# Down products of a decoder layer in 16-bit pairs, with scales normalised by powers of two

**Trace summary.** One profiled execution on the slowest core, in us unless ns is written; L12 is line 12 of the kernel. 1 busy time (PEld: TensorE's weight loads), 2 busy tenths in 40 slices (PEclk: granted clock), 3 DMA queues, 4 the chain that ended last, 5 costly groups with the idle time before them and its releaser, 6 DMA issues.

```text
span 1896.1 us, 25592 instructions
## 1 busy us (share of the span) xinstructions
PE 1848.0 (97%) x8256; PEld 1153.1 (61%) x8256; DVE 1242.1 (66%) x2510; ACT 792.4 (42%) x1499; POOL 333.1 (18%) x310
## 2 busy tenths in 40 slices
PE   6999999999999999999999999999999999999999
PEld 5677666666666666665555555555555555555555
DVE  6878887778868798987555555555555555555543
ACT  4777666666757676672222222222222222222221
POOL 1422122211312133310111011101111111111100
PEclk9999999999999999999999999999999999999999
DMA  6777578565856578861111111111111111111102
GB/s 134 155 154 154 121 151 181 126 136 116 173 133 130 121 142 163 153 130 37 55 53 44 50 53 46 48 49 55 44 50 49 56 42 50 50 58 41 50 20 89
DMA packets 444802, 173.63 MB, mean 92 GB/s; under 512 B 366632, under 2 KB 419624, under 8 KB 444712
## 3 DMA queue, kind: packets, MB, share of 16 engines
q1 hardware_dynamic: 444712, 172.55, 40.2%
HBM read 79.44 MB, written 4.98 MB: 45 GB/s over the span
## 4 chain that ended last, share of the span: by engine, by line
PE 53%; DVE 0%; issue 0%; ACT 0%
PE bank L202 18%; PE bank L204 18%; PE bank L203 18%; PE bank L403 0%; DVE x L1536 0%; DVE act_buf L1521 0%; DVE inter_lo L1529 0%; ACT inter_hi L1474 0%
## 5 line engine op out<-in xcount | busy, mean ns | idle before, releaser
L1464 ACT ACTIVATE act_buf<-bank,row_now 128x512 f32<-128x512 f32 x128 | 87.9, 687 | 477.0 <-PE bank L204 477.0
L375 POOL TENSOR_TENSOR dq_w<-dq_turned,scale_cols 128x512 f32<-128x512 f16 x90 | 105.9, 1176 | 828.3 <-DMA dq_turned<-dq_codes 787.0
L1147 DVE SCALAR_TENSOR_TENSOR prob<-prob,rinv 128x512 f16<-128x512 f32 x272 | 236.4, 869 | 12.1 <-ACT prob L993 11.3
L985 ACT ACTIVATE prob<-bank,neg_max 128x512 f32<-128x512 f32 x272 | 186.6, 686 | 130.6 <-DVE neg_max L1153 125.7
L202 PE MATMUL bank<-wd_hi,inter_hi 128*128 128x512 f32 x512 | 224.6, 439 | 0.8 <-DVE x L1536 0.8
L993 ACT ACTIVATE prob<-prob,rinv 128x512 f16<-128x512 f32 x272 | 195.9, 720 | 60.8 <-DVE rinv L1142 57.8
L1521 DVE SCALAR_TENSOR_TENSOR act_buf<-bank,row_now,act_buf 128x512 f32<-128x512 f32 x128 | 96.0, 750 | 189.9 <-PE bank L204 189.9
L1474 ACT ACTIVATE inter_hi<-act_buf 128x512 fp32r<-128x512 f32 x128 | 80.9, 632 | 303.8 <-DVE act_buf L1521 303.8
L1153 DVE TENSOR_REDUCE neg_max<-bank 128x1 f32<-128x512 f32 x272 | 186.1, 684 | 31.7 <-PE bank L204 29.8
L204 PE MATMUL bank<-wd_hi,inter_lo 128*128 128x512 f32 x512 | 200.3, 391 | 0.0
L203 PE MATMUL bank<-wd_lo,inter_hi 128*128 128x512 f32 x512 | 198.9, 389 | 0.0
(11 more groups left out here) (178 smaller groups left out, 3696.7 us busy)
## 6 DMA issues: line engine op xcount, KB each, us to landing
scale_cols<-scales_T SPq DMA_DIRECT2D x96, 256.0 KB
wq_st<-in_L_attn_Wq_dram SPq DMA_DIRECT2D x64, 256.0 KB, 3.6
wo_st<-in_L_attn_Wo_dram SPq DMA_DIRECT2D x64, 256.0 KB, 3.2
x<-in_x_dram SPq DMA_DIRECT2D x16, 256.0 KB, 3.4
packed<-L_ffn_gate_W_packed_dram SPq DMA_DIRECT2D x16, 256.0 KB, 3.0
packed<-n_L_ffn_up_W_packed_dram SPq DMA_DIRECT2D x16, 256.0 KB, 3.1
packed<-L_ffn_down_W_packed_dram SPq DMA_DIRECT2D x16, 256.0 KB, 4.1
out_dram<-x SPq DMA_DIRECT2D x3, 1024.0 KB, 4.3
```

Of the source, the lines that this page charges most:

```text
L375: ins = pool.tensor_tensor(dq[2][n % 2], dq[1][n % 2], scale_cols[:, n % 3, :], ALU.mult)
L985: act.activation(prob[:, j % 2, :], ps_s[j % 2][:], ACT.Exp, bias=neg_max[:, p, j:j + 1], accum_out=rsum[:, p, j:j + 1]).then_inc(exp_made, 1)
L1147: dve.scalar_tensor_tensor(out=prob16[:, j, 1, :], in0=prob[:, j % 2, :], scalar=rinv14[:, h % 2, j:j + 1], in1=prob16[:, j, 0, :], op0=AL ...
L1464: act.activation(act_buf[n][:], product_banks(g, b, n)[0][:], ACT.Gelu_apprx_tanh, scale=row_now[:, gp, n, 0:1]).then_inc(gelu_made, 1)
```

**Starting point.**

| what | before |
|---|---|
| median of 3 runs (lowest to highest) | 1898.35 us (1898.05 to 1899.44) |
| profiled execution: its own time, and its span | 1897.9 us, 1896.1 us |
| mean granted TensorE clock | 0.998 of full speed |
| busy share: TensorE (PE) / VectorE (DVE) / ScalarE (ACT) / GpSimd (POOL) | 97% / 66% / 42% / 18% |
| longest waits of TensorE: one for the first layer norm; four for `q_lo` | 10.2 us; 5.9 us in all |
| loads of 256 KB, median time from issue to landing, by kind | 3.0 to 4.3 us |

**Task.**

```python
x = x + attn(layernorm(x))          # 16 heads, one key and value head; x is (4, 512, 512)
x = x + xattn(layernorm(x), ctx)    # cross attention
x = x + ffn(layernorm(x))

def ffn(x, ...):
    # 4-bit codes (two per byte), one scale per block of 32 along the last axis
    Wg = dequant_nvfp4(gate_W_packed, gate_scales)   # 4096 x 512
    Wu = dequant_nvfp4(up_W_packed, up_scales)       # 4096 x 512
    Wd = dequant_nvfp4(down_W_packed, down_scales)   # 512 x 4096
    gate = xt @ Wg.T
    up = xt @ Wu.T
    inter = gelu_tanh(gate) * up
    return inter @ Wd.T
```

**Patch.** The down product's operands, `wd` (the down weights) and `inter` (the elementwise result), become 16-bit pairs. So that they fit, `inter` is multiplied by a power of two made of the largest gate and up row scales, and `wd` by one made of the largest down scale; `add_down` multiplies the sum by the factor that undoes both. The largest scales are found in batch 0: each partition's own by VectorE, then stored to DRAM and loaded to all partitions, then reduced. The context tile `ctxT`, which had used the buffers of `wd0`, gets its own. The sign bits of the codes are made in the place of the codes, without a second buffer.

```diff
-        wd0 = keep("wd0_hi", [P, NCH, D], F32R), keep("wd0_lo", [P, NCH, D], F32R)
+        wd0 = keep("wd0_hi", [P, NCH, D], F16), keep("wd0_lo", [P, NCH, D], F16)
...
-            dve.tensor_scalar(b, a, 3, SIGN_BITS, ALU.logical_shift_left, ALU.bitwise_and).then_inc(dq_sign, 1)
-            dve.wait_ge(dq_sign, u + 1)
-
             if not (isinstance(g, int) and g == 0 and n < 2):
                 dve.wait_ge(codes_turned[n % 2], slot_uses(g, n, 2) * 16)
-            dve.scalar_tensor_tensor(out=codes, in0=a, scalar=CODE_BITS, in1=b, op0=ALU.bitwise_and,
+            dve.tensor_scalar(codes, a, 3, SIGN_BITS, ALU.logical_shift_left, ALU.bitwise_and).then_inc(dq_sign, 1)
+            dve.wait_ge(dq_sign, u + 1)
+            dve.scalar_tensor_tensor(out=codes, in0=a, scalar=CODE_BITS, in1=codes, op0=ALU.bitwise_and,
                                      op1=ALU.bitwise_or).then_inc(dq_bits, 1)
...
-            act.activation(weight_place(sets, k)[0], dq[2][n % 2], ACT.Copy).then_inc(w_hi_made, 1)
+            scale = 1.0 if k < 2 * NCH else down_factor[:]
+            act.activation(weight_place(sets, k)[0], dq[2][n % 2], ACT.Copy, scale=scale).then_inc(w_hi_made, 1)
...
-            hi = hi if k < 2 * NCH else f32(hi)
-            dve.tensor_tensor(lo, dq[2][n % 2], hi, ALU.subtract).then_inc(w_lo_made, 1)
+            if k < 2 * NCH:
+                ins = dve.tensor_tensor(lo, dq[2][n % 2], hi, ALU.subtract)
+            else:
+                ins = dve.scalar_tensor_tensor(out=lo, in0=dq[2][n % 2], scalar=down_factor[:], in1=hi, op0=ALU.mult,
+                                               op1=ALU.subtract)
+            ins.then_inc(w_lo_made, 1)
...
-            ctxT = wd0
+            ctxT = pair("ctxT", [P, CC, S])
...
+                        if j == 2 and s == 6 and first:
+                            sp.wait_ge(tops_made, 3)
+                            with nc.allow_non_contiguous_dma(reason="three columns, once"):
+                                sp.dma_start(tops_kept.rearrange("(p m) -> p m", m=3), tops[:]).then_inc(tops_stored, 16)
+                        if j == 0 and s == 7 and first:
+                            sp.wait_ge(tops_stored, 16)
+                            sp.wait_ge(scales_scaled, 3)
+                            sp.dma_start(tops_all.rearrange("p q m -> p (q m)"), tops_kept.partition_broadcast(P))\
+                              .then_inc(tops_loaded, 16)
...
+                def tops_of_down():
+                    dve.tensor_reduce(down_max[:, 0:1], scales_raw[2], AX.X, ALU.max)
+                    dve.tensor_reduce(down_max[:, 1:2], scales_raw[2], AX.X, ALU.min, negate=True).then_inc(tops_made, 1)
+
+                def tops_here():
+                    dve.wait_ge(tops_made, 1)
+                    dve.tensor_scalar(tops[:, 2:3], down_max[:, 0:1], down_max[:, 1:2], SMALLEST, ALU.max, ALU.max)\
+                       .then_inc(tops_made, 1)
+                    dve.wait_ge(tops_made, 2)
+                    dve.tensor_scalar(tops[:, 2:3].bitcast(I32), tops[:, 2:3].bitcast(I32), EXPONENT, None,
+                                      ALU.bitwise_and)
+                    dve.wait_ge(rows_prepared, 3)
+                    dve.tensor_reduce(tops[:, 0:2], row_max[:], AX.X, ALU.max).then_inc(tops_made, 1)
+
+                def factors():
+
+                    dve.wait_ge(tops_loaded, 16)
+                    dve.tensor_reduce(top[:], tops_all.rearrange("p q m -> p m q"), AX.X, ALU.max)\
+                       .then_inc(factors_made, 1)
+                    dve.wait_ge(factors_made, 1)
+                    dve.tensor_scalar(out_factor[:], top[:, 0:1], top[:, 1:2], None, ALU.mult).then_inc(factors_made, 1)
+                    dve.wait_ge(factors_made, 2)
+                    dve.reciprocal(inter_factor[:], out_factor[:])
+                    dve.reciprocal(down_factor[:], top[:, 2:3]).then_inc(factors_made, 1)
+                    dve.wait_ge(factors_made, 3)
+                    dve.tensor_scalar(inter_factor[:], inter_factor[:], 1.0 / 2048.0, None, ALU.mult)
+                    dve.tensor_scalar(down_factor[:], down_factor[:], 2048.0, None, ALU.mult)
+                    dve.tensor_scalar(out_factor[:], out_factor[:], top[:, 2:3], None, ALU.mult)\
+                       .then_inc(factors_made, 1)
+                    dve.wait_ge(factors_made, 4)
+                    dve.tensor_scalar(row_back[:, :, 1], row_back[:, :, 1], inter_factor[:], None, ALU.mult)\
+                       .then_inc(factors_made, 1)
...
+                        if s == 4 and j == 2 and first:
+                            tops_of_down()
+                        if s == 5 and j == 2 and first:
+                            tops_here()
+                        if s == 7 and j == 2 and first:
+                            factors()
...
-            wd = [wd0, pair("wd1", [P, NCH, D])]
-            inter = [pair(f"inter{n}", [P, NCH, S]) for n in range(2)]
+            wd = [wd0, pair16("wd1", [P, NCH, D])]
+            inter = [pair16(f"inter{n}", [P, NCH, S]) for n in range(2)]
...
-                    dve.tensor_tensor(i[1][:, n, :], act_buf[n][:], f32(i[0][:, n, :]), ALU.subtract)\
+                    dve.tensor_tensor(i[1][:, n, :], act_buf[n][:], i[0][:, n, :], ALU.subtract)\
                        .then_inc(in_lo_made, 1)
...
-                    dve.tensor_tensor(xt, bank_d[t % 2][:], xt, ALU.add).then_inc(down_added, 1)
+                    dve.scalar_tensor_tensor(out=xt, in0=bank_d[t % 2][:], scalar=out_factor[:], in1=xt, op0=ALU.mult,
+                                             op1=ALU.add).then_inc(down_added, 1)
```

More of the change, by code:

```diff
@@ L104, in decoder_layer @@
         row_back = keep("row_back", [P, F // P, 2])
+        tops = keep("tops", [P, 3])
+        down_max = keep("down_max", [P, 2])
+        tops_all = packed[:, 0, 0:3 * P].bitcast(F32).rearrange("p (q m) -> p q m", m=3)
+        top = keep("top", [P, 3])
+        inter_factor = keep("inter_factor", [P, 1])
+        down_factor = keep("down_factor", [P, 1])
+        out_factor = keep("out_factor", [P, 1])
+        tops_kept = nc.dram_tensor("tops_kept", (P * 3,), F32, kind="Internal").ap()
         row_now = keep("row_now", [P, 2, NCH, 2])
-        code_bits = keep("code_bits", [P, 2, 256], I32)
+        code_bits = keep("code_bits", [P, 256], I32)
         scales_T = nc.dram_tensor("scales_T", (3, P * 512), F32, kind="Internal").ap()
@@ L180, in decoder_layer @@
         rows_prepared = sem("rows_prepared")
+        tops_made = sem("tops_made")
+        tops_stored = sem("tops_stored")
+        tops_loaded = sem("tops_loaded")
+        factors_made = sem("factors_made")
         scales_scaled = sem("scales_scaled")
@@ L325, in unit_codes @@
             u, codes = unit_index(g, n), dq[0][n % 2]
-            a, b = code_bits[:, 0, :], code_bits[:, 1, :]
+            a = code_bits[:]
             if k < 2 * NCH:
@@ L727, in slot @@
                         if j == 1 and last and 0 <= s - 1 - UNIT0 < UNITS:
+                            if s - 1 == UNIT0:
+                                pool.wait_ge(factors_made, 5)
                             unit_weight(pool, hn_dq, 0, 0, s - 1 - UNIT0, ORDER[s - 1 - UNIT0])
@@ L1030, in slot @@
                         if j == 2 and last and 0 <= s - 1 - UNIT0 < UNITS:
+                            if s - 1 == UNIT0:
+                                act.wait_ge(factors_made, 5)
                             unit_hi(act, hn_dq, first_sets, 0, s - 1 - UNIT0, ORDER[s - 1 - UNIT0])
```

**Outcome.** Change in run time: -1.0%.

The kernel with the change takes 1878.7 us (median of 4 runs, 1877.54 to 1879.63); the kernel before, run beside it, 1898.2 us (4 runs, 1897.31 to 1899.44). The ratio is 0.9897, with a 95% interval of 0.9879 to 0.9914. The forecast was 1878 us, within 1875 to 1882.

A forecast was written before the change was run, and what follows sets the result against it. TensorE was taken to bound the feed-forward stage, never idling there. From 1898.35 us, 20.6 us were taken off for the down matmuls and 0.5 us added for a stall: 1878.3 us, 8 times in 10 within 1875 to 1882.

The forecast's parts named there:

- The bound: Feed-forward stage: TensorE sets the pace, busy 300.00 of 300 us, so a matmul's time is the stage's time.
- the longer addition on VectorE: Feed-forward stage: scaling in add_down adds some 0.06 us on VectorE, over 40% free; nothing reaches TensorE.
- The gain: Feed-forward down products: 1536 matmuls as 16-bit pairs take 13.4 ns less each, 20.6 us, nearly all on the path.
- The even split: Feed-forward half step: the 12 down matmuls share 2.75 us evenly, 0.2295 us each against 0.2161 in 16 bits.
- The term that was mis-sized: Batch 0: DRAM round trip issued about 5.5 us before VectorE waits, loads landing in 3 to 4 us; 0.5 us charged.
- The other half of that step: Batch 0: VectorE's added reductions and tiny steps, some 3 us over four heads, against 12.85 us free.
- The rival: Down products: the 13.4 ns belong to their place (two banks, emptied in turn), not type; 1901 us; chance of slower 0.02.

**Why the prediction was right, and where it was off.**

The forecast was 1878 us, 20.6 us won and 0.5 us lost; 1878.7 us was measured. The main cause was named rightly: TensorE sets the pace of the feed-forward part, and its down matmuls are shorter in 16-bit pairs than in fp32r. With only the types put back the half step of 24 gate and up and 12 down matmuls went from 7.77 us to 7.94 us, its value before the change, and the kernel took 1900.29 us, against 1897.25 us for the kernel before beside it. What in an fp32r matmul takes the longer time stays open.

- **The bound held.** TensorE was expected never to idle in the feed-forward part. It is busy 300.00 of 300 us there before and after, so each nanosecond of a matmul counts in full. That the longer addition on VectorE would not reach TensorE held but for one wait near the end, which went from 0.8 to 1.1 us.
- **The gain held, a little small.** The step of a down matmul was worked out as 229.5 ns, against 216.1 ns in 16 bits, times 1536 matmuls: 20.6 us. The mean durations that it quotes as agreeing say less: the three forms of the down matmul had 439, 391 and 389 ns, against 379 ns, and a mean duration is not a step. In the profiled runs the feed-forward part became 21.41 us shorter (1018.61 to 997.20). All 36 matmuls of a half step now pass in 7.77 us, 215.8 ns each. The Trainium skill, page "TensorE: Matmul & The Clock Gate", section "Wait — 56ns, not 53.3ns?", has N / 2.4 GHz plus about 2.5 ns from start to start, 215.7 ns for 512 columns; the trace agrees.
- **The price is not the same for each matmul.** The forecast shared the difference out evenly over the down matmuls. With half of them in fp32r, in two groups of three and no longer in one of twelve, 0.13 of the 0.17 us of a half step stayed, where an even split leaves 0.085. Within the twelve a step is 229.1 ns, within a group of three 235 ns. The even split gave the right sum, because all of the price went away together.
- **It is not the length of the load of the stationary operand.** That load takes 188 ns in fp32r and 98 ns in 16 bits, and an obvious reading is that the step follows it. With the types put back and 64 stationary columns in place of 128, which leaves out half of the down product, the load took 135 ns and the half step stayed, at 7.96 us. The Trainium skill, page "TensorE: Matmul & The Clock Gate", section "Weight-path perf modes — Fast Weight Load (FWL) and DoubleRow", has the fast load on for 128 weights of a type other than FP32 and about twice as fast; the ratio of 188 to 98 ns agrees. But the load, at 188 ns, is shorter than the step of 229.1 ns and runs beside the matmul ahead.
- **The term that was mis-sized is batch 0.** "I charge 0.5 us" for the round trip of the largest scales, since the load would be issued "about 5.5 us" before VectorE waits. The queue did come to that place 5.3 us before; but a transpose, which held the queue for 3.31 us (1.85 us at that place before the change), and a weight load stood ahead, whose time the forecast had put at nothing. The load was issued 1.3 us before, and landed 4.3 us after its issue. VectorE waited 3.00 us, TensorE 2.23 us behind it, and the attention part became 2.23 us longer. When VectorE took the scales two heads later, the attention part was back at 850.17 us (850.22 before the change) and the kernel took 1875.08 us. The other half of that step was right: the added work on VectorE, forecast at some 3 us and 3.8 us by the trace, fit into its free time.
- **The two misses cancel in part.** In the feed-forward part 0.8 us more was won, in the attention part 1.7 us more was lost. The two parts together give 21.41 - 2.23 = 19.2 us, and the medians differ by 19.5 us. The profiled spans differ by 20.7 us, since in the changed kernel's trace the first head came 1.55 us earlier, which nothing in the change explains. That the time landed 0.7 us from the forecast is in part luck.
- **The rival fell.** That the 13.4 ns belong to the down products' place, their two banks emptied in turn, and not to their type, would have left the half step at 7.94 us. Banks and order are the same after, and the step is that of gate and up.

**What to carry to other kernels.**

Where TensorE is never idle, work out the distance between two starts of a matmul in each type from the timeline, and multiply; some nanoseconds in each of 1536 matmuls were 1.1% of this kernel. Where products of two types alternate, change all of one type at once: with half of them changed, three quarters of the price stayed (0.13 of 0.17 us). A value that is made once through DRAM should be taken as late as its first use allows, since its load queues behind whatever the queue issues first (here 1.3 us of a lead of 5.3 us were left), and all later work of the engine that waits is late with it.

**What the runs showed of the hardware.**

- An fp32r matmul of 128 x 128 by 512 columns steps at 229.1 ns in a group of twelve, and at 235 ns in a group of three among 16-bit ones, where one in 16 bits steps at 215.8 ns, at the same granted clock of 1.00.
- A pause of TensorE of 2.2 us may cost more than itself. In the changed kernel the clock was 1.00 behind it; with the types put back the same pause (2.26 us) was followed by a granted clock of 0.57 from 108 to 112 us, in which 16-bit matmuls started 0.43 us apart (the 1.2 GHz level), and 1.00 from 112 us on. That kernel's attention part took 1.7 us more than the changed kernel's. With half the stationary columns the pause was 1.95 us, and the same stretch was at 0.64; with half of the down matmuls in fp32r it was 1.70 us, and the clock stayed at 1.00. So the length of the pause alone does not order them (1.00 behind 2.23 us, 0.64 behind 1.95). What decides between the two was not tried.
- A transpose by DMA of the same size held the queue that issues it for 1.85 us before the change and for 3.31 us after it, at one place of batch 0, where the change has a store of 12-byte pieces issued ahead of it; in the four other kernels with that store it was 3.05 to 3.79 us. That the store is the cause is not shown: the kernel before has one of 3.08 us at 69.65 us. What is issued behind starts that much later.
